# A program of its own for the first sequence's attention in a one-layer transformer kernel

### What is the reference?

```python
x = layernorm(x + attn(x))      # 16 heads of 16; no softmax
x = layernorm(x + ffn(x))

# attn: q, k, v = x Wq', x Wk', x Wv';  qf, kf = softplus(q) + 1e-6, softplus(k) + 1e-6
# for each row t, per head:
kv = kv + outer(kf[t], v[t]);  z = z + kf[t]
out[t] = (qf[t] @ kv) / (qf[t] @ z + 1e-6)
# then out @ Wo'

# ffn: every weight is +1 or -1 (boolean k0, k1, k2), s0, s1, s2 are scalars
h = s0 * (concat(x, -x) @ sign(k0));  h = 2 * relu(h)      # 1024
h = s1 * (h @ sign(k1));              h = 2 * relu(h)      # 1024
h = s2 * (h @ sign(k2))                                    # 256
```

### What does the change do?

The attention of sequence 0 gets functions of its own (`opening`) on TensorE, ScalarE, VectorE and GpSimd; the loop's `step` loses its branches for a pass without FFN. In the opening:

- the loads of the key weights and of the transposed input are split into two halves of the input dimension, and the loop's reload of the input as well; the keys are projected half by half;
- TensorE runs seven fp16 products of zeros before the first load has landed;
- the key transposes, the denominators and the states write to the two FFN banks, idle until then; the denominator is one fp32 product where it was two in a rounded format;
- from chunk 1 on VectorE masks half of each group's scores; ScalarE copies the other half out of its bank and GpSimd masks it;
- the reciprocals of chunks 1 to 3 and the states move from ahead of the chunks into them;
- the first FFN weights are made by ScalarE (two scaled copies) and GpSimd (their difference) where VectorE made them; ScalarE makes the second weights between other work, and the third weights after the last normalised rows.

Cut to its core:

```diff
+        k0_minus = h1[:, 0, 0:2 * G, :].rearrange("p (g n) t -> p g (n t)", g=G)
...
+        open_kv = ffn_ps[0][:, 0:G * P].rearrange("p (g t) -> p g t", g=G)
...
             def load_x(b):
-                sp.dma_start(xt_sb[:], xt_rows[b]).then_inc(xt_in.sem, 16)
+                for d in range(G):
+                    sp.dma_start(xt_sb[:, d, :], xt_rows[b, :, d, :]).then_inc(xt_in[d].sem, 16)
...
-            sp.dma_start(wk[:], wk_t.rearrange("(g p) n -> p g n", p=P)).then_inc(wk_in, 16)
-            load_x(0)
+            for d in range(G):
+                sp.dma_start(wk[:, d, :], wk_t[d * P:(d + 1) * P, :]).then_inc(wk_in[d], 16)
+                sp.dma_start(xt_sb[:, d, :], xt_rows[0, :, d, :]).then_inc(xt_in[d].sem, 16)
...
+            def opening():
+                pe.wait_ge(warm_ready, 1)
+                for _ in range(WARM):
+                    pe.matmul(ffn_ps[0][:], x1t[:, 0, 0, 0:P], x1t[:, 0, 0, :], start=True, stop=True)
+                for d in range(G):
+                    pe.wait_ge(wk_in[d], 16)
+                    pe.wait_ge(xt_in[d].sem, xt_in[d].at(0, 16))
+                    for g in range(G):
+                        mm = pe.matmul(att_ps[g][:], wk[:, d, g * P:(g + 1) * P], xt_sb[:, d, :],
+                                       start=(d == 0), stop=(d == G - 1))
+                        if d == G - 1:
+                            mm.then_inc(att_full.sem, 1)
+                pe.wait_ge(wq_in, 16)
+                project_q(0, 0, True)
+                project_q(0, 1, True)
+                pe.wait_ge(wv_in, 16)
+                project_v(0, 0)
+                project_v(0, 1)
+                pe.wait_ge(const_in, CONST_IN)
+                pe.wait_ge(feat.sem, feat.at(0, G))
+                turn_k(ffn_ps[0], (0, 1))
+                turn_k(ffn_ps[1], (2,))
+                opening_denominator(0)
+                opening_scores(0, 0)
+                opening_denominator(1)
+                opening_scores(0, 1)
+                opening_weigh(0)
+                opening_scores(1, 0)
+                pe.wait_ge(den_ready.sem, den_ready.at(0, 1))
+                sum_kv(0, 0, open_kv)
+                pe.wait_ge(wo_in, 16)
+                project_out(0, 0)
+                pe.wait_ge(kv_ready.sem, kv_ready.at(0, 1))
+                sum_kv(0, 1, open_kv)
+                opening_scores(1, 1)
+                opening_weigh(1)
+                opening_scores(2, 0)
+                pe.wait_ge(kv_ready.sem, kv_ready.at(0, 2))
+                sum_kv(0, 2, open_kv)
+                project_out(0, 1)
+                opening_scores(2, 1)
+                opening_weigh(2)
+                opening_scores(3, 0)
+                project_out(0, 2)
+                opening_scores(3, 1)
+                opening_weigh(3)
+                project_out(0, 3)
+            def opening_denominator(g):
+                pe.wait_ge(kt_ready.sem, kt_ready.at(0, 2 + g))
+                pe.wait_ge(qz_ready.sem, qz_ready.at(0, g + 1))
+                pe.matmul(ffn_ps[g][:], blocks[:], zc[:, g, :], start=True, stop=True).then_inc(att_full.sem, 1)
+            def opening_scores(c, g):
+                n = c * G + g
+                if n > 0:
+                    pe.wait_ge(open_masked, 2 * n if n <= G else n + G)
+                else:
+                    pe.wait_ge(feat.sem, feat.at(0, 2 * G))
+                if n > G:
+                    pe.wait_ge(open_kept, n - G)
+                strips(0, c, g)
+            def opening_weigh(c):
+                if c == 0:
+                    pe.wait_ge(v_ready.sem, v_ready.at(0, C))
+                else:
+                    pe.wait_ge(kv_ready.sem, kv_ready.at(0, c))
+                    pe.wait_ge(attn_ready.sem, attn_ready.at(0, c))
+                    weigh_state(c)
+                for g in range(G):
+                    n = c * G + g
+                    pe.wait_ge(open_masked, 2 * (n + 1) if n < G else n + 1 + G)
+                    if n >= G:
+                        pe.wait_ge(open_cut, n + 1 - G)
+                    mm = weigh_group(c, g)
...
+            opening()
             pe.wait_ge(w0_ready, 2 + G)
             pe.wait_ge(w12_ready, 2 * FT)
...
+            def opening():
+                for n in range(2 * G):
+                    exp(0, n)
+                    log(0, n)
+                act.wait_ge(const_in, CONST_IN)
+                split_q(0, 0)
+                act.wait_ge(kt_full.sem, kt_full.at(0, 1))
+                copy_k(ffn_ps[0], (0, 1))
+                pad_v(0, 0)
+                act.wait_ge(kt_full.sem, kt_full.at(0, 2))
+                copy_k(ffn_ps[1], (2,))
+                split_q(0, 1)
+                pad_v(0, 1)
+                denominator(0, 0, ffn_ps)
+                denominator(0, 1, ffn_ps)
+                act.wait_ge(scal, 6)
+                act.wait_ge(k0_in, 16)
+                first_weights(0)
+                keep_scores(1, 0)
+                first_weights(1)
+                keep_scores(1, 1)
+                act.wait_ge(k1_in, 16)
+                sign1(0)
+                high_x1(0, 0)
+                keep_scores(2, 0)
+                sign1(1)
+                keep_scores(2, 1)
+                sign1(2)
+                high_x1(0, 1)
+                keep_scores(3, 0)
+                sign1(3)
+                keep_scores(3, 1)
+                sign1(4)
+                high_x1(0, 2)
+                for d in range(5, FT):
+                    sign1(d)
+                high_x1(0, C - 1)
+                act.wait_ge(k2_in, 16)
+                for d in range(FT):
+                    act.activation(w2[:, d, :], k2_raw[:, d, :], ACT.Copy, bias=-1.0,
+                                   scale=2.0).then_inc(w12_ready, 1)
...
+            def keep_scores(c, g):
+                act.wait_ge(s_full.sem, s_full.at(0, c * G + g + 1))
+                act.activation(s_sb[:, c % 2, g, 2:4, :, :],
+                               s_ps[:, 2:4, 0:2 * P].rearrange("p a (h t) -> p a h t", h=2),
+                               ACT.Copy).then_inc(open_kept, 1)
+            def sign1(d):
+                act.activation(w1[:, d, :], k1_raw[:, d, :], ACT.Identity, bias=c1[:, 1:2],
+                               scale=c1[:, 0:1]).then_inc(w12_ready, 1)
+            def first_weights(g):
+                act.activation(w0[:, g, :], k0_raw[:, g, :], ACT.Identity, scale=c0[:]).then_inc(w0_parts, 1)
+                act.activation(k0_minus[:, g, :], k0_raw[:, G + g, :], ACT.Identity,
+                               scale=c0[:]).then_inc(w0_parts, 1)
...
+            def opening():
+                clamp(0, 0)
+                clamp(0, 1)
+                features(0, 0)
+                dve.wait_ge(feat.sem, feat.at(0, 1))
+                clamp(0, 2)
+                features(0, 1)
+                prefix(0, 0)
+                dve.wait_ge(feat.sem, feat.at(0, 2))
+                clamp(0, 3)
+                features(0, 2)
+                prefix(0, 1)
+                features(0, 3)
+                dve.wait_ge(const_in, CONST_IN)
+                dve.tensor_copy(blocks_r[:], blocks[:]).then_inc(blocks_ready, 1)
+                scales()
+                for g in range(G):
+                    opening_mask(0, g, 0)
+                    opening_mask(0, g, 1)
+                invert(0, 0)
+                for c in range(C - 1):
+                    divide(0, c)
+                    opening_mask(c + 1, 0, 0)
+                    keep_state(0, c, open_kv)
+                    norm1(0, c)
+                    opening_mask(c + 1, 1, 0)
+                    invert(0, c + 1)
+                    normalise1(0, c)
+                    low_x1(0, c)
+                divide(0, C - 1)
+                norm1(0, C - 1)
+                normalise1(0, C - 1)
+                low_x1(0, C - 1)
+            def opening_mask(c, g, half):
+                pairs = slice(2 * half, 2 * half + 2)
+                dve.wait_ge(s_full.sem, s_full.at(0, c * G + g + 1))
+                dve.tensor_tensor(s_sb[:, c % 2, g, pairs, :, :],
+                                  s_ps[:, pairs, 0:2 * P].rearrange("p a (h t) -> p a h t", h=2),
+                                  causal[:].unsqueeze(1).unsqueeze(1).to_broadcast([P, 2, 2, P]),
+                                  ALU.mult).then_inc(open_masked, 1)
...
-                dve.wait_ge(k0_in, 16)
-                for g in range(G):
-                    dve.tensor_tensor(w0[:, g, :], k0_raw[:, g, :], k0_raw[:, G + g, :],
-                                      ALU.subtract).then_inc(scal, 1)
-                dve.wait_ge(scal, 9)
-                for g in range(G):
-                    dve.tensor_scalar(w0[:, g, :], w0[:, g, :], c0[:], None, ALU.mult).then_inc(w0_ready, 1)
...
+            dve.memset(x1t[:, 0, 0, :], 0.0).then_inc(warm_ready, 1)
...
+            def opening():
+                times_prefix(0, 0)
+                times_prefix(0, 1)
+                for c in range(1, C):
```

(145 more changed lines are left out.)

193 lines of the change are left out of this document (87 added, 106 removed).

### What does the profiler show before the change?

One profiled execution on the slowest core, in us unless ns is written; L12 is line 12 of the kernel. 1 busy time (PEld: TensorE's weight loads), 2 busy tenths in 40 slices (PEclk: granted clock), 3 DMA queues, 4 the chain that ended last, 5 costly groups with the idle time before them and its releaser, 6 DMA issues.

```text
span 1186.0 us, 21760 instructions
## 1 busy us (share of the span) xinstructions
PE 1140.6 (96%) x7968; PEld 657.6 (55%) x7968; DVE 781.9 (66%) x1503; ACT 416.7 (35%) x785; POOL 198.6 (17%) x455
## 2 busy tenths in 40 slices
PE   5689999999999999999999999999999999999988
PEld 3345655555565565656556565555656556565544
DVE  5665757677575776757577575766757577575742
ACT  4333251613416142251614325152341614325132
POOL 2010210302122030211302121030211202021011
PEclk8589999999999999999999999999999999999989
DMA  5010200101011010100101010010100101010000
GB/s 157 14 24 18 55 18 22 49 4 49 18 36 35 13 43 19 49 18 22 49 13 40 18 40 31 19 52 4 49 18 25 46 13 40 18 53 0 9 27 18
DMA packets 62030, 36.84 MB, mean 31 GB/s; under 512 B 38592, under 2 KB 57920, under 8 KB 62016
## 3 DMA queue, kind: packets, MB, share of 16 engines
q1 hardware_dynamic: 62016, 36.66, 10.9%
HBM read 19.86 MB, written 8.39 MB: 24 GB/s over the span
## 4 chain that ended last, share of the span: by engine, by line
PE 87%; DVE 7%; DMA 4%; issue 1%; POOL 1%; ACT 0%; SPq 0%; POOLq 0%; DVEq 0%
PE ffn_ps L442 38%; PE s_ps L364 7%; PE ffn_ps L456 6%; PE att_ps L407 6%; PE att_ps L418 5%; PE ffn_ps L428 5%; PE s_ps L428 5%; PE att_ps L337 4%; PE s_ps L327 4%; DMA x1t<-x1p 3%; PE att_ps L401 2%; DVE st L774 2%; PE att_ps L388 2%; DVE y L815 1%; PE s_ps L347 1%
## 5 line engine op out<-in xcount | busy, mean ns | idle before, releaser
L442 PE MATMUL ffn_ps<-h,w 128*128 128x512 f16 x2048 | 475.3, 380 | 0.0
L442 PEld LDWEIGHTS ffn_ps<-h,w 128*128 128x128 f16 x2048 | 190.6, 98 | 239.5 <-issue 39.0
L630 ACT ACTIVATE h<-ffn_ps 128x512 f16<-128x512 f32 x192 | 112.8, 596 | 379.9 <-PE ffn_ps L442 373.8
L806 DVE SCALAR_TENSOR_TENSOR h<-ffn_ps,h 128x512 f16<-128x512 f32 x192 | 127.6, 677 | 130.6 <-ACT h L630 130.5
L752 DVE TENSOR_TENSOR s_sb<-s_ps,causal 128x512 f32<-128x512 f32 x256 | 167.2, 685 | 33.9 <-PE s_ps L364 28.9
L456 PE MATMUL ffn_ps<-w,h 128*128 128x256 f16 x1024 | 122.1, 273 | 0.0
L976 POOL TENSOR_TENSOR rs<-mv,consts 128x1 f32<-128x1 f32 x64 | 12.1, 189 | 629.8 <-DVE mv L778 629.8
L759 DVE RECIPROCAL den<-den 128x256 f32<-128x256 f32 x64 | 111.4, 1742 | 0.0
L456 PEld LDWEIGHTS ffn_ps<-w,h 128*128 128x128 f16 x1024 | 97.6, 98 | 22.9 <-issue 7.9
L364 PE MATMUL s_ps<-q_par,kf 32*128 32x256 f32 x1024 | 95.6, 444 | 11.7 <-DVE s_sb L752 8.0
L612 ACT ACTIVATE x1p<-x 128x256 f16<-128x256 f32 x64 | 26.7, 417 | 226.8 <-DVE x L792 226.8
(11 more groups left out here) (70 smaller groups left out, 1313.0 us busy)
## 6 DMA issues: line engine op xcount, KB each, us to landing
xt_sb<-x_t_dram SPq DMA_DIRECT2D x16, 512.0 KB, 3.5
x_sb<-x_dram SPq DMA_DIRECT2D x64, 128.0 KB, 2.0
out_dram<-y SPq DMA_DIRECT2D x64, 128.0 KB, 1.9
h<-k_dram SPq DMA_DIRECT2D x1, 1024.0 KB, 9.4
x1t<-x1p SPq DMA_TRANSPOSE x64, 2.6
h<-k_dram SPq DMA_DIRECT2D x1, 512.0 KB, 6.8
wk<-wk_t_dram SPq DMA_DIRECT2D x1, 256.0 KB, 2.8
wq<-wq_t_dram SPq DMA_DIRECT2D x1, 256.0 KB, 4.6
```

Of the source, the lines that this page charges most:

```text
L442: mm = pe.matmul(ps[:], w1[:, d, m * P:(m + 1) * P], h1[:, h, d, :], start=(d == 0 and h == 0), stop=(d == FT - 1 and h == 1))
L630: act.activation(to[:, 0, m, :], of, ACT.Relu).then_inc(high_ready.sem, 1)
L806: dve.scalar_tensor_tensor(out=to[:, 1, m, :], in0=of, scalar=0.0, in1=to[:, 0, m, :], op0=ALU.max, op1=ALU.subtract).then_inc(low_ready.s ...
```

### How fast was the old version?

| | |
|---|---|
| three runs | 1186.46, 1187.82, 1188.64 us; median 1187.82 |
| profiled execution | 1187.84 us; its span 1186.0 us |
| mean granted TensorE clock | 0.977 of full speed |
| busy share: TensorE, VectorE, ScalarE, GpSimd | 96%, 66%, 35%, 17% |
| VectorE reciprocal of one chunk (128x256) | 1742 ns |
| VectorE mask of one half of a group's scores (128x512) | 685 ns |
| share of TensorE in the chain that ended last | 87% |

### Faster or slower?

Run time went down by 1.1%.

The changed kernel takes 1174.12 us (median of four runs, 1172.87 to 1175.72); the kernel before, timed beside it, takes 1187.14. The ratio is 0.9889, with a 95% interval from 0.9877 to 0.9902: 13.0 us faster, inside the predicted range.

A forecast was written before the change was run, and what follows sets the result against it. The prediction held the opening bound by a four-engine chain, the later loop by TensorE. First division 17.5 us earlier, chunks some 23 us, about 3 us given back: first FFN product 17 us sooner, 1171 us, between 1163 and 1179.

The forecast's parts named there:

- A chain through four engines binds, not TensorE: In the opening, before the first FFN product: waits between four engines set the time, though TensorE is busy 49.36 of 75.61 us.
- First division at 24 us: First chunk of the opening: its division was to come at about 24 us instead of 41.48, 17.5 us earlier.
- The features: Start of the opening: warm weight passes and keys projected by input halves were to bring the feature maps some 4 us sooner.
- the rest of the way: From features to first division: small scale operations, four masks, one reciprocal and the weighing, counted at about 9 us.
- The weights on VectorE: Between last feature map and first division: making the first FFN weights was counted on the chain; no separate size given.
- The reciprocals and states: Ahead of the first division: three states and four reciprocals counted on the chain, one reciprocal to stay; no separate size.
- The denominators: Ahead of the first division: the two-part denominator was to be dropped; no separate size given.
- Chunks of 23 us: First to last division in the opening: some 23 us instead of 26.45, about 8 us a chunk at the low clock.
- Three microseconds given back at the end: Behind the last division: TensorE waits for ScalarE's third weights, so the next keys' projection leaves the shadow, about 3 us.
- The feared cost of the split reload: In the loop, the way to a slower kernel: 1.3 us per pass, 19.5 in all, giving 1190 us; slower had chance 0.03.

### Why the total was right and two of its terms were not

**The main cause.** The change is 13.0 us faster (0.9889, 0.9877 to 0.9902) because the attention of the first sequence ends sooner: the first FFN product starts at 62.65 us instead of 75.61. Two causes overlap in it. One is TensorE's clock. Before, it stood at 0.50, 1.2 GHz, from 22 to 66 us, and the products on the chain took nearly twice their time. The kernel before with nothing changed but products of zeros in TensorE's waits held 1.00 and took 1178.61 us, 9.25 less. The output product, in the kernel before and then with the zeros:

```profile
42.05 2.04 PE L418 MATMUL att_ps<-wo,attn 128*128 128x256 f32 x4 [0.71 <-DVE attn L765]
```

```profile
39.31 1.10 PE L419 MATMUL att_ps<-wo,attn 128*128 128x256 f32 x4 [0.17 <-DVE attn L785]
```

The changed kernel's mean clock up to the first FFN product is 0.89 instead of 0.71, so it has part of these 9.25 us; how large a part was not isolated. The other cause is a shorter chain, and it counts most ahead of the first division: that came 17.33 us earlier, where the full clock alone brought the kernel before 2.74. Put back one by one, the two-part denominators cost 4.8 us, the old order of states and reciprocals 2.7 and the first weights on VectorE 0.9 (differences of medians, the last two not clear of the spread). These prices hold some clock as well, for the mean clock of the first 62.65 us fell with them to 0.79, 0.85 and 0.83. All three together cost 5.25. Against both causes stand 5.4 us given back behind the last division.

**"A chain through four engines binds, not TensorE": half of this step failed.** The prediction found the right stretch and the chain, and reckoned the chunks at the low clock, but behind the features no term of its sum was a gain of the clock, as if the speed of TensorE's products did not matter there. They were links of that chain: the chunks fell from 26.45 to 20.14 us when only the clock was held.

The Trainium skill, page "TensorE: Matmul & The Clock Gate", section "What's actually happening", has the half rate as the default state, which activity releases. The traces agree: before, TensorE waited 3.64 us up to 23.45, and the clock was at 0.50 from 22; in the changed kernel it waited 6.00 us up to 57.26, and the clock fell to 0.50 in that wait and was back at 1.00 from 61 us, behind the projection's unbroken products. With the waits filled it never fell in the opening.

**First division at 24 us: right, at 24.15, but not for each reason given.** The features came 2.9 us earlier, not 4, and the rest of the way took 8.5 us, not 9: part of the hit is two small misses that cancel. The weights on VectorE, counted as part of the chain, were worth 0.9 us in all, which is within the spread. The reciprocals and states did leave the front, but in part as a shift: put back, they moved the first division 6.15 us later and took 2.77 us out of the chunks, at a net price of 2.7. The denominators, which the prediction named only in passing, weighed most of the parts put back alone.

**Chunks of 23 us: missed, they took 25.45.** A term that was not in the sum is a wait of VectorE for GpSimd. Two normalisations of 128x256 took 2.14 and 2.21 us, and each ended with the GpSimd difference of 2.12 us that had begun just ahead of it (29.12 + 2.12 = 31.24; 29.25 + 2.14 = 31.39). With that difference issued one place earlier they took 0.82 and 0.32 us, the chunks 22.74, and the kernel 1171.43 us. The prediction had taken work moved to GpSimd as free. A second term is TensorE's: the second chunk alone took 10.65 us, where the first took 8.07. There the product of the third state stands ahead of the output product and waited 3.02 us for VectorE's copy of the state before it, and the clock fell to 0.50 (33.62, 1.15 us, for a product that took 0.71 at 1.00). With GpSimd's difference moved this chunk still took 9.77 us; no run moved the state's product.

The Trainium skill, page "SBUF — State Buffer", section "SBUF: two separate sides", says that GpSimd and VectorE share a pair of ports as an exclusive lock, held for the whole instruction, so that the other one blocks; of VectorE's operations it names those in a two-port mode or with two inputs from SBUF. The trace agrees on the blocking: 2.14 us beside GpSimd's 2.12, against 0.41 alone; whether the normalisation is in such a mode no run shows. Not every operation was hit: beside GpSimd's masks of 1.26 us VectorE's masks, which read the scores from PSUM, kept their 0.69 us, and the reciprocal, which like the normalisation reads its tensor from SBUF, kept its 1.74.

**Three microseconds given back at the end: the mechanism was right, the size was 5.4.** The third weights, made last on ScalarE, did take the next keys' projection out of the shadow. The sum had it at its old 3.70 us; TensorE, without work for 6.00 us ahead of it, ran it mostly at the low clock, in 5.55. With the third weights made earlier it took 3.70 us again, the FFN started at 56.97 instead of 62.65, and the kernel took 1168.05 us, 6.1 less. The misses in the chunks and here, 2.4 us each, do not cancel; the total is inside the range because that is 16 us wide.

**The feared cost of the split reload did not come.** From the first FFN product to the end of the span it is 1110.39 us before and 1108.45 after. The 1.3 us for each pass, at which that fear was priced, came from no row.

**What the prediction did not name: the weighing ahead of the next scores.** In the kernel before TensorE makes the next chunk's first scores before it weighs the values of this one; in the changed kernel it weighs first, and the first half as soon as its masks are there. With order, denominators, weights and masks all put back, but not this, a chunk at full clock took 5.72 us; in the kernel before with zeros, at full clock too, 7.38. From the start of VectorE's last mask to the division, a stretch without zeros, it is 3.24 us there and 1.52 with the weighing first:

```profile
42.88 0.68 DVE L772 TENSOR_TENSOR s_sb<-s_ps,causal 128x512 f32<-128x512 f32 x1
...
46.12 0.42 DVE L785 TENSOR_TENSOR attn<-att_ps,den 128x256 f32<-128x256 f32 x1 [2.22 <-PE att_ps L408]
```

```profile
46.64 0.68 DVE L972 TENSOR_TENSOR s_sb<-s_ps,causal 128x512 f32<-128x512 f32 x1
...
48.16 0.43 DVE L867 TENSOR_TENSOR attn<-att_ps,den 128x256 f32<-128x256 f32 x1 [0.51 <-PE att_ps L429]
```

No run took this order back alone, so its share of the 13.0 us is not shown.

**What stays open.** With order, denominators, weights and masks all put back the kernel still took 1177.42 us, 10.4 less than the kernel before beside it. Its chunks ran at full clock from 42 us, where the kernel before stayed at 0.50 until 66. What remains different there is the earlier start, the idle banks, and the weighing ahead of the next scores; which of these let the clock come back was not isolated. Nor is it known how much of the 13.0 us is clock and how much chain, for a shorter wait serves both.

### What carries over to other kernels?

In a stretch bound by waits, look at the granted clock of TensorE before shortening the chain: if it is 0.50 there, every product on the chain is at half speed, and harmless products in the waits are a cheap test of what that costs (9.25 us here). Moving work to an idle engine is not free where it shares something with the engine that binds: put it where that engine runs operations that it does not block. And what is made last on a side engine must not be what the main engine waits for at the next stage; moving eight short operations earlier was worth 6.1 us, nearly half as much as the whole change.

### What was not expected of the hardware?

Dividing the masks over three engines brought nothing: with order, denominators and weights put back, all masks on VectorE took 1177.42 us (0.9912, 0.9896 to 0.9929), shared masks 1179.37 (0.9937, 0.9920 to 0.9954). GpSimd's 1.26 us mask held VectorE's normalisation for 1.35 us where it takes 0.41 alone. And seven products of zeros ahead of the first load gained only about 1 us: with them the first projection took 4.43 to 5.02 us, without them 6.03, and in the kernel's time the gain of 0.8 us is inside the spread.
